# Constant matmuls on TensorE before and between the first transposes of a GNN and FFN kernel, and x loaded as whole rows

**Profiler page.** How to read it: one execution, slowest core, us unless ns; L and a number is a source line. 1 busy time by engine, 2 the same in 40 slices (tenths; PEclk the granted TensorE clock), 3 DMA queues, 4 the chain that set the end, 5 groups by cost and what they waited for, 6 DMA issues and landing times.

```text
span 357.2 us, 5231 instructions
## 1 busy us (share of the span) xinstructions
PE 329.4 (92%) x1879; PEld 298.4 (84%) x1880; DVE 268.4 (75%) x490; ACT 175.9 (49%) x288; POOL 175.9 (49%) x171
## 2 busy tenths in 40 slices
PE   0699999999999999999999999999999899997961
PEld 0698988888999999999999989999998688884520
DVE  4899999876476767968995576867778624979675
ACT  1834553243434355643346577977898533205200
POOL 5484994776776778000487246453768500002012
PEclk9999999999999999999999999999999999999988
DMA  7849636374626273943333713123352100000004
GB/s 243 276 152 321 223 131 219 125 247 118 209 88 225 93 242 105 371 160 118 117 119 117 207 45 97 33 78 105 103 157 78 48 2 0 2 0 0 2 9 167
DMA packets 19080, 46.01 MB, mean 129 GB/s; under 512 B 4096, under 2 KB 9072, under 8 KB 19056
## 3 DMA queue, kind: packets, MB, share of 16 engines
q1 hardware_dynamic: 13296, 36.33, 31.4%
q10 hardware_dynamic: 3552, 6.95, 5.6%
q0 software_dynamic: 2208, 2.42, 2.3%
HBM read 38.58 MB, written 3.96 MB: 119 GB/s over the span
## 4 chain that ended last, share of the span: by engine, by line
PE 77%; DVE 17%; issue 1%; DMA 1%; ACT 1%; POOL 1%; SPq 0%; DVEq 0%
PE psum L458 21%; PE psum L459 21%; PE psum L460 21%; PE psum L597 4%; DVE same L1036 3%; DVE overridden L1038 2%; PE psum L562 2%; PE psum L714 2%; PE psum L563 2%; DMA rows<-x_rows 1%; PE psum L471 1%; DVE ffn_out L1308 1%; DVE yT_lo L1024 1%; DVE rows L1317 1%; PE psum L539 1%
## 5 line engine op out<-in xcount | busy, mean ns | idle before, releaser
L751 ACT ACTIVATE w_hi<-raw 128x1024 fp32r<-128x1024 f32 x56 | 58.6, 1054 | 20.7 <-PE psum L460 20.0
L458 PE MATMUL psum<-xT_hi,w_hi 128*128 128x384 f32 x192 | 64.9, 338 | 1.4 <-POOL w_lo L369 0.8
L460 PE MATMUL psum<-xT_hi,w_lo 128*128 128x384 f32 x192 | 64.5, 336 | 0.0
L459 PE MATMUL psum<-xT_lo,w_hi 128*128 128x384 f32 x192 | 64.5, 336 | 0.0
L397 POOL DMA_INDIRECT layer<-staged x48 | 52.5, 1094 | 22.9 <-issue 11.9
L951 DVE TENSOR_TENSOR w_lo<-raw,w_hi 128x1024 fp32r<-128x1024 f32 x38 | 50.5, 1335 | 10.3 <-ACT w_hi L751 9.9
L369 POOL TENSOR_TENSOR w_lo<-raw,w_hi 128x1024 fp32r<-128x1024 f32 x18 | 46.7, 2604 | 13.5 <-ACT w_hi L751 11.3
L423 POOL TENSOR_SCALAR probs<-probs,row_inv 128x384 f32<-128x384 f32 x48 | 27.3, 585 | 38.7 <-DVE row_inv L1056 38.7
L458 PE MATMUL psum<-yT_hi,w_hi 128*128 128x384 f32 x128 | 43.2, 338 | 0.0
L460 PE MATMUL psum<-yT_hi,w_lo 128*128 128x384 f32 x128 | 43.1, 336 | 0.0
L459 PE MATMUL psum<-yT_lo,w_hi 128*128 128x384 f32 x128 | 43.0, 336 | 0.0
(11 more groups left out here) (176 smaller groups left out, 724.2 us busy)
## 6 DMA issues: line engine op xcount, KB each, us to landing
raw<-weights SPq DMA_DIRECT2D x56, 512.0 KB, 3.5
ffn_raw<-w_gate_up ACTq DMA_DIRECT2D x6, 512.0 KB
layer<-picked ACTq DMA_DIRECT2D x3, 576.0 KB, 6.7
rows<-x_rows SPq DMA_DIRECT2D x6, 256.0 KB, 4.3
k_hi<-k_hi SPq DMA_DIRECT2D x16, 96.0 KB, 2.9
k_lo<-k_lo SPq DMA_DIRECT2D x16, 96.0 KB, 2.9
ffn_raw<-w_down ACTq DMA_DIRECT2D x4, 352.0 KB
out_rows<-rows SPq DMA_DIRECT2D x5, 256.0 KB, 2.1
```

Source lines behind the costliest of these rows:

```text
L458: pe.matmul(out_ap, a_hi, b_hi, start=first, stop=False)
L459: pe.matmul(out_ap, a_hi, b_lo, start=False, stop=False)
L460: return pe.matmul(out_ap, a_lo, b_hi, start=False, stop=last)
L751: act.activation(w_hi[:, r, :], raw[r][:], ACT.Copy).then_inc(hi_split, 1)
```

**Timings so far.**

| what | value |
|---|---|
| time, median of 3 runs | 357.75 us (357.56 to 359.87) |
| the profiled execution's own time | 358.96 us |
| its span in the trace | 357.2 us |
| TensorE (PE) busy | 329.4 us, 92% of the span |
| VectorE (DVE) busy | 268.4 us, 75% |
| ScalarE (ACT) busy | 175.9 us, 49% |
| GpSimd (POOL) busy | 175.9 us, 49% |
| mean granted TensorE clock | 0.992 |
| chain that ended last, by engine | PE 77%, DVE 17%, issue, DMA, ACT and POOL 1% each |

**Reference program.**

```python
def _layernorm(x, axis=-1, eps=1e-05):
    m = jnp.mean(x, axis=axis, keepdims=True)
    v = jnp.var(x, axis=axis, keepdims=True)
    return (x - m) / jnp.sqrt(v + eps)
...
    q = x @ wq.T + bq
    k = x @ wk.T + bk
    v = x @ wv.T + bv
...
    x = x + _L0_gnn_ref(_layernorm(x, axis=-1), edge_index, edge_type_5, ...)
    x = x + _L0_ffn_ref(_layernorm(x, axis=-1)[None], ...)[0]
```

**Modification.** SyncE loads x as three transfers of whole rows, with one semaphore each, and VectorE and GpSimd wait for these. TensorE waits for the first tile's rows, then issues 26 matmuls of constants (a bf16 identity by 256 columns of a constant tile read as bf16) into PSUM bank 0, and 8 more between the transposes of tile 0 and those of tile 1. Nothing reads these products. The new name I16 is not used.

```diff
-        x_landed = [sem(f"x_landed{n}") for n in range(2 * NT)]
+        x_landed = [sem(f"x_landed{n}") for n in range(NT)]
...
             for m in range(NT):
-                for h in range(2):
-                    s = slice(h * HALF, (h + 1) * HALF)
-                    sp.dma_start(rows[:, m, s], x.rearrange("(m p) f -> p m f", p=P)[:, m, s]) \
-                        .then_inc(x_landed[2 * m + h], 16)
+                sp.dma_start(rows[:, m, :], x.rearrange("(m p) f -> p m f", p=P)[:, m, :]).then_inc(x_landed[m], 16)
...
-            for n in range(2 * NT):
-                pool.wait_ge(x_landed[n], 16)
+            for m in range(NT):
+                pool.wait_ge(x_landed[m], 16)
...
+            def warm_up(count):
+
+                for _ in range(count):
+                    pe.matmul(bank[0][:, 0:2 * P], ident_b[:], ones[:].bitcast(BF16), start=True, stop=True)
+
             pe.wait_ge(ident_ready, 1)
+            pe.wait_ge(x_landed[0], 16)
+            warm_up(26)
             for n in range(2 * NT):
                 m, c = n // 2, n % 2
+                if n == 2:
+                    warm_up(8)
                 if m < NT - 1:
                     pe.wait_ge(norm_ready, m + 1)
                 else:
...
             for m in range(NT + 1):
                 if m < NT:
-                    dve.wait_ge(x_landed[2 * m], 16)
+                    dve.wait_ge(x_landed[m], 16)
                     dve.bn_stats(stats[:, m, 0, :], rows[:, m, 0:HALF])
-                    dve.wait_ge(x_landed[2 * m + 1], 16)
                     step(dve.bn_stats(stats[:, m, 1, :], rows[:, m, HALF:F]))
                     variance(0, m)
```

More of the change, by code:

```diff
@@ L13 @@
 I32 = mybir.dt.int32
+I16 = mybir.dt.int16
 RING = 4
```

**Forecast.** The first 18 us were taken as bound by x's landing, VectorE's work on tile 1, sixteen transposes, then six xT_lo subtractions. Gains of 0.55 and some 0.9 us, about 1.4 us together, gave 356.3 us, range 355.1 to 357.9 us.

**Outcome.** Run time went up by 0.78%.

The changed kernel took 360.69 us (median of 6 runs, 360.63 to 361.94) against 357.99 us of the kernel before (6 runs, 357.13 to 359.87). The ratio is 1.0078, with a 95% interval from 1.0050 to 1.0105: it is slower by 2.7 us. The profiled execution of the changed kernel is the longest of its six: the spans of the other five are 358.9 to 359.1 us.

A forecast was written before the change was run, and what follows sets the result against it.

The forecast's parts named there:

- Step one: In the first 18 us: faster transposes and an earlier landing of x together gain about 1.4 us, 0.4% of the time.
- the two shares: At the start: sixteen transposes in 2.0 instead of 3.69 us gain 0.55 us; x landing earlier gains some 0.9 us.
- Step two: After the first 18 us: all later stages follow, so the gain of about 1.4 us reaches the end nearly whole.
- The other side that the prediction named: At the start: constants stay slow, hold up tile 1 by about 0.6 us, x lands no earlier: 358.4 us; no chance given.

**Why the prediction was wrong.**

**The main cause.** The kernel became 2.7 us slower because TensorE stood idle between the first projection, V, and the one behind it, V2, from 49.5 to 53.16 us but for 0.2 us of small matmuls, and then ran at the 1.2 GHz level: the granted clock fell from 1.00 to 0.50, and the first 15 matmuls of V2 took 6.32 us instead of 3.60. V2 also started 0.49 us later than before. With constants multiplied in that idle time, and all else as in the changed kernel, the clock stayed at 1.00 and the kernel took 359.11 us against 358.66 us of the kernel before, 1.0014 of it instead of 1.0078. With the idle time made longer in the kernel before, which has no constants at the start, the clock fell to 0.50 as well, and the first nine matmuls of V2 took 1.4 us more. The Trainium skill says the same in "TensorE: Matmul & The Clock Gate", section "HAM oscillation — how this bites in real kernels": a wait between groups of matmuls lets the clock fall, and the next group starts cold. The trace agrees, with 0.50 in the window from 54 to 56 us.

**Step one, the gain at the start: right in its sum, with the two shares turned round.** The prediction put 1.4 us on it, 0.55 from faster transposes and 0.9 from the earlier landing of x. VectorE's last xT_lo part ended 1.56 us earlier (16.40 instead of 17.96 us), 0.68 us by the earlier start of VectorE's subtractions and 0.88 us because the six took 3.68 instead of 4.56 us. That the errors of the two shares made up for each other is luck. The earlier landing is no accident of one trace: the transposes of tiles 1 and 2 start at 12.05 to 12.25 us in the four traces with whole rows and at 12.73 to 13.78 us in the three with halves. The constants made these sixteen transposes fast (1.97 us instead of 3.67), and with the constants alone xT_lo ended 1.08 us earlier. With the whole rows alone it ended at 16.32 us, so there the constants would have added nothing, but in that one trace the sixteen transposes took 2.44 us by themselves, for a reason that no run shows.

**Step two, "a gain here should reach the end nearly whole": this is the step that failed.** It took the change to act in the first 18 us only, with all later stages simply following. But V2 waits for VectorE, which is busy almost without a break from 16 to 51 us: in the chain of the kernel before, VectorE's comparisons and reductions run from 26 to 49 us. VectorE started this work 1.56 us earlier and reached the low part of V2's first weights 0.54 us later (50.97 instead of 50.43 us). TensorE, meanwhile, had lost its wait of 0.8 us for GpSimd in the middle of V and finished V 2.3 us earlier. An earlier TensorE ahead of a VectorE that is no earlier is only idle time, and here 2.72 us were lost behind it at the slow clock, more than the whole gain at the start.

**Why VectorE was no earlier.** Its comparisons read two operands from SBUF and so do GpSimd's subtractions, and where the two met here, the one that started second took longer. In the changed kernel GpSimd starts at 29.20 us and the comparison at 29.70 us; the comparison takes 2.97 us. Before, the comparison was first by 0.25 us and took 1.21 us, and the subtraction 3.20 instead of 2.39 us. With most of GpSimd's subtractions left out of four weight units the comparisons beside them took 1.21 us, V2 started 3.1 us earlier than in the changed kernel, at 50.05 us, and the kernel took 356.04 us against 358.62 us. The Trainium skill has this rule in "SBUF — State Buffer", section "Who interferes with whom": a VectorE instruction with two SBUF inputs contends with a GpSimd instruction that reads SBUF, and the order of issue decides which one blocks. The trace agrees with both orders, by the numbers above.

**What turned the order round is known one step back and no further.** GpSimd's subtraction waits for ScalarE, which first issues four transfers (the clearing of the edge layers). In the four traces with early constants ScalarE issued the last three in 2.94 to 2.97 us, and in the three without in 3.72 to 4.24 us; the first of the three took 0.50 us in the four and 2.26 to 2.31 us in the others. So ScalarE, and GpSimd behind it, came some 0.7 us earlier (ScalarE at 28.06 us, against 28.75 us with the whole rows alone). Why these transfers are issued faster there was not tried and stays open. That it comes with the constants is shown, by one trace of each kernel: with the constants alone the kernel took 361.91 us against 358.66 us, with the third comparison at 2.98 us; with the whole rows alone it took 357.54 us, with the third comparison at 1.21 us. One of its ten executions took 361.70 us and has no trace, so whether the order can turn round without constants too is open.

**The other side that the prediction named, slow constants that hold up tile 1, didn't come.** The 26 constants took 4.74 us, the 8 more 1.04 us, and all of them were over at 11.74 us, ahead of the normalised tile 1 at 12.20 us. The kernel became slower in another way, by the wait and the slow clock ahead of V2.

**What to carry to other kernels.**

Making a stage of one engine faster or earlier is worth what the next meeting point with the other engines allows; follow the engine that ends last there, and not the one with the highest share. On TensorE, time won ahead of such a wait can be lost again at a slow clock behind it, so look at the granted clock in the windows behind the wait, and put filler matmuls into the wait if the clock falls there. Where VectorE and GpSimd both read two operands from SBUF, a shift of 0.7 us turned round who started first here, so price both orders.

**What the runs showed of the hardware that was not expected.**

- The clock fell without one unbroken idle stretch: it came after waits of 1.64 and 1.84 us with two small matmuls of 0.21 us between them, and after 1.26 and 1.70 us in the kernel before with a longer wait. With one wait of 0.7 us at this place, as in the kernel before, it didn't come.
- The same waits don't always bring the fall. The last projection of the kernel waits for VectorE with single matmuls between the waits, in the kernel before (first two lines) as in the changed one (third line), and the last wait is 0.79 us in both. (The 1.59 us of the first line hold one more matmul, whose record is missing: these traces have 17 of the 18.) Before, the clock fell there (0.71 from 345 to 350 us), and the sixteen matmuls took 5.32 us; after, it stayed at 1.00, and they took 3.65 us. They took 5.32 us in five of the seven traces. For the end this was worth only 0.3 us: from the start of these matmuls to the end of VectorE's last step it is 8.6 us before and 8.3 us after.

```profile
343.25 0.39 PE L739 MATMUL psum<-downT,hqT 128*128 128x512 bf16 x1 [1.59 <-DVE hqT L1301]
344.43 5.32 PE L739 MATMUL psum<-downT,hqT 96*128 96x512 bf16 x16 [0.79 <-DVE hqT L1301]
```
```profile
347.73 3.65 PE L746 MATMUL psum<-downT,hqT 96*128 96x512 bf16 x16 [0.79 <-DVE hqT L1307]
```

- How long the slow stretch at V2 lasted differed, in one trace of each kernel: the V2 matmuls followed each other at 0.43 us twelve times in the changed kernel, seven times with the constants alone and five times in the kernel before with the longer wait. The traced execution of the changed kernel is its longest by 1.1 us, so twelve need not be its usual number.
- The granted clock is not the whole story at the start of a span: in the kernel before it reads 1.00 from 0 to 18 us, while the transposes there are 0.23 us apart, against 0.125 us late in the kernel. There the pace of the matmuls has to be read, not the column.
- A small VectorE step can take as long as the GpSimd subtraction beside it: the step that writes edge_cell, on 48 elements a partition, took 2.42 us before, where it started 0.01 us behind a subtraction of 2.39 us, and 0.25 us after, while GpSimd was idle.
